# Raw images loaded in both layouts; token norm and forward transform merged into one stage

### What is the reference?

```python
def _gn(v, G=32, eps=1e-5):
    B_, H_, W_, C_ = v.shape
    g = v.reshape(B_, H_, W_, G, C_ // G)
    m = jnp.mean(g, axis=(1, 2, 4), keepdims=True)
    s = jnp.var(g, axis=(1, 2, 4), keepdims=True)
    return ((g - m) / jnp.sqrt(s + eps)).reshape(v.shape)
...
x = x + _L0_conv_ref(_gn(x), ...)
...
def instance_norm(x, g, b):
    mu = jnp.mean(x, axis=(-2, -1), keepdims=True)
    var = jnp.var(x, axis=(-2, -1), keepdims=True)
    return (x - mu) * jax.lax.rsqrt(var + EPS) * g[:, None, None] + b[:, None, None]
...
tokens = x.reshape(b * t, 1, H, W)
tokens_norm = instance_norm(tokens, norm1_g, norm1_b)
k = fno_layer(tokens_norm, key_w, key_skip_w, key_skip_b, (Hs, Ws))
...
xft = jnp.fft.rfftn(x, axes=(-2, -1), norm='forward')
```

### Which lines change?

The scratch tensor and its round trip are gone. The sync queue loads the raw input twice: 32 groups of 4 images with image rows as partitions into 15 slots, and, between groups 3 and 12, the four quarters of images_a. TensorE transforms the raw groups at once, while VectorE takes the statistics of each quarter (128 calls of 128 elements in place of 32 of 512). The group norm's mean is subtracted and its factor multiplied in place on the transformed half (half33), in four chunks on ScalarE, and the second transform follows the chunks. The token's own statistics come from the group sums. images_a is normalized later, 16 groups by VectorE beside the second transform and 16 by ScalarE in stage_weights. Both transforms stay in f32.

```diff
@@ -43,6 +43,7 @@
 LOWT = 4
 HC = 34
 GRP = 4
+SLOTS = 15
 NG = NI // GRP
 UN = 4
 TRIPLES = (NI + 2) // 3
@@ -227,15 +228,20 @@
         m.colsH = sb(l0, "cols_high", [P, P], F16)[0:FM]
         m.colsL = sb(l0, "cols_low", [P, P], F16)[0:FM]
         m.unity = sb(l0, "unity", [P, P])[:, :]
+        norms = sb(l0, "norms", [P, 160])
+        m.norms = [norms[:, 32 * i:32 * i + 32] for i in range(5)]
+        m.rstd, m.back = m.norms[3], m.norms[4]
         m.ust = shared[:, :].rearrange("p (s t w) -> p s t w", s=2, t=GRP)
         m.tmp = m.modes[:, :, 0:GRP * NW]
     b = m.b[:, :, :].rearrange("p a b -> p (a b)")
     m.half33 = b[:, 0:P * FQ].rearrange("p (t x) -> p t x", t=P)
...
+    m.threes = m.coef.rearrange("p x y -> p (x y)")[:, 0:3 * P]
+    m.three = m.threes.rearrange("p (j h) -> p j h", j=3)[0:3 * FM]
     m.square = m.a[:, :, :].rearrange("p a b -> p (a b)")[:, 0:FM * FM]
     m.spreadc, m.shift, m.row8 = m.turned[:, 1408:1536], m.turned[:, 1536:1664], m.turned[0:1, 1664:1792]
...
+    m.slots = b[:, 8448:8448 + SLOTS * GRP * NW].rearrange("p (s t w) -> p s t w", s=SLOTS, t=GRP)
+    m.wide = m.mixw.rearrange("p r k c -> p (r k c)")[:, 0:2 * P]
     m.prod = b[:, 0:8192].rearrange("p (k h t) -> p k h t", k=4, h=HEADS)
     m.hg = b[:, 8448:8448 + FQ * FQ]
     m.probT = b[:, 8448:10496].rearrange("p (h t) -> p h t", h=HEADS)
@@ -320,22 +326,39 @@
...
+def stage_tokens(nc, held, m, ins, const):
+    s = semaphores(nc, held, "tokens", "dft tables x0 x1 x2 x3 weights cleared scalars v sums averaged added rooted split "
+                                       "first copied spread picked fixed high second evicted")
+    slot = [nc.alloc_semaphore(f"tokens_slot_{i}") for i in range(SLOTS)]
+    held.extend(slot)
+    arrived = [s.x0, s.x1, s.x2, s.x3]
     x = ins['x'].rearrange("b t h w -> (b t) h w")
+    cols = ins['x'].rearrange("b t h w -> h (b t) w")
     Q = NH // 4
     nt = m.keep.shape[1]
+    convs = ['query', 'key', 'value', 'proj']
+    work = m.modes.rearrange("p c m -> p (c m)")
+    gs = work[:, 0:768].rearrange("p (q g k) -> p q g k", q=4, g=32)
+    total, dev = work[:, 768:800], work[:, 800:1056].rearrange("p (g q e) -> p g q e", g=32, q=4)
+    inside, mean, var, rstd, _ = m.norms
+    wide = m.wide
+    ready, shift = wide[:, 0:P], wide[:, P:2 * P]
+    sq = wide[:, 0:2 * P].rearrange("p (g q e) -> p g q e", g=32, q=4)
+    per = 6
+    rounds = FQ // per
+    chunks = [(0, 6), (6, 18), (18, 42), (42, 66)]
     with nc.Block() as block:
         @block.sync
         def _(sp):
...
+            for g in range(NG):
+                if g >= SLOTS:
+                    sp.wait_ge(s.first, g - SLOTS + 1)
+                sp.dma_start(m.slots[:, g % SLOTS], cols[:, g * GRP:g * GRP + GRP, :]).then_inc(slot[g % SLOTS], 16)
+                if g in (3, 6, 9, 12):
+                    q = g // 3 - 1
+                    sp.dma_start(m.a[:, q * Q:q * Q + Q, :], x[:, q * Q:q * Q + Q, :]).then_inc(arrived[q], 16)
         @block.gpsimd
         def _(pool):
@@ -352,99 +375,155 @@
         @block.scalar
         def _(act):
+            def scalar(i):
+                src = ins[SCALARS[i]]
+                if len(src.shape) == 2:
+                    src = src.rearrange("a b -> (a b)")
+                act.dma_start(m.sc[:, i:i + 1], src.partition_broadcast(P)).then_inc(s.scalars, 16)
+            def conv(i):
...
+            act.dma_start(m.dft, const[:, nt:nt + FQ]).then_inc(s.dft, 16)
             act.dma_start(m.keep[:, :], const[:, 0:nt]).then_inc(s.tables, 16)
...
+            act.dma_start(m.tab[:, FQ:], const[:, nt + FQ:nt + m.tab.shape[1]]).then_inc(s.tables, 16)
+            act.dma_start(m.threes, const[:, nt + m.tab.shape[1]:]).then_inc(s.tables, 16)
             act.wait_ge(s.cleared, 1)
             with nc.allow_non_contiguous_dma(reason="skip weights and biases, a few numbers"):
...
+                for g in range(NG):
+                    act.wait_ge(s.first, g + 1)
+                    act.copy(m.half33[:, g * GRP:g * GRP + GRP, :],
+                             m.ps[g % 4][:, 0:GRP * FQ].rearrange("p (t x) -> p t x", t=GRP)).then_inc(s.copied, 1)
+                    if g < len(SCALARS):
+                        scalar(g)
+                    elif g < len(SCALARS) + len(convs):
+                        conv(g - len(SCALARS))
+                    if g == 28:
+                        act.wait_ge(s.added, 1)
+                        act.activation(rstd, var, ACT.Sqrt).then_inc(s.rooted, 1)
+                    if g == 30:
+                        act.wait_ge(s.added, 2)
+                        act.activation(m.col[:, 4:5], m.col[:, 3:4], ACT.Sqrt).then_inc(s.rooted, 1)
+            act.wait_ge(s.fixed, 1)
+            for lo, hi in chunks:
+                for b in range(NB):
+                    t = slice(NT * b, NT * b + NT)
+                    e = act.activation(m.half33[:, t, lo:hi], m.half33[:, t, lo:hi], ACT.Copy, scale=m.col[:, 16 + b:17 + b])
+                e.then_inc(s.high, 1)
+            for r in range(rounds):
+                act.wait_ge(s.second, r + 1)
             act.wait_ge(s.tables, 48)
             act.wait_ge(s.weights, 16 * 8)
             act.wait_ge(s.scalars, 16 * (len(SCALARS) + 7))
         @block.tensor
         def _(pe):
...
+            pe.wait_ge(s.dft, 16)
+            for g in range(NG):
+                pe.wait_ge(slot[g % SLOTS], 16 * (g // SLOTS + 1))
+                reached(pe, s.copied, g - 3)
+                for j in range(GRP):
+                    mm = pe.matmul(m.ps[g % 4][:, j * FQ:j * FQ + FQ], m.slots[:, g % SLOTS, j, :], m.dft,
+                                   start=True, stop=True)
+                mm.then_inc(s.first, 1)
+                if g == 25:
+                    pe.wait_ge(s.tables, 48)
+                    pe.wait_ge(s.sums, 1)
+                    pe.matmul(m.ps[4][:, 0:32], m.batch, total, start=True, stop=True).then_inc(s.averaged, 1)
+                if g == 27:
+                    pe.wait_ge(s.sums, 2)
+                    pe.matmul(m.ps[5][:, 0:32], m.batch, var, start=True, stop=True).then_inc(s.averaged, 1)
+            pe.wait_ge(s.spread, 1)
+            pe.matmul(m.ps[6][:, 0:NB], ready, m.ident[:, 0:P:NT], start=True, stop=True)
+            pe.matmul(m.ps[6][:, NB:2 * NB], shift, m.ident[:, 0:P:NT], start=True, stop=True).then_inc(s.picked, 1)
+            begins = [lo for lo, _ in chunks]
+            for k in range(FQ):
+                r, j = divmod(k, per)
+                if k in begins:
+                    pe.wait_ge(s.high, begins.index(k) + 1)
+                if j == 0:
+                    reached(pe, s.evicted, r - 3)
+                o = m.ps[4 + r % 4][:, j * FQ:j * FQ + FQ]
+                mm = pe.matmul(o, m.half33[:, :, k], m.dft, start=True, stop=True)
+                if j == per - 1:
+                    mm.then_inc(s.second, 1)
         @block.vector
         def _(vec):
             c = Chain(vec, s.v)
...
+            pairs = gs.rearrange("p q g (e k) -> p g q e k", e=2)
+            for q in range(4):
+                vec.wait_ge(arrived[q], 16)
+                for g in range(32):
+                    e = vec.bn_stats(gs[:, q, g, :], m.a[:, q * Q:q * Q + Q, g * 4:g * 4 + 4])
+            c.step(e)
+            vec.tensor_reduce(total, pairs[:, :, :, :, 1], AX.XY, ALU.add).then_inc(s.sums, 1)
+            c.step(vec.tensor_reduce(inside, pairs[:, :, :, :, 2], AX.XY, ALU.add))
             vec.wait_ge(s.averaged, 1)
...
+            c.step(vec.tensor_scalar(mean, m.ps[4][:, 0:32], 0.125, None, ALU.mult))
+            c.step(vec.tensor_tensor(dev, pairs[:, :, :, :, 1], over(over(mean, 2, 4), 3, 2), ALU.subtract))
             c.step(vec.tensor_tensor(sq, dev, dev, ALU.mult))
...
+            c.step(vec.tensor_reduce(var, sq, AX.XY, ALU.add))
+            c.step(vec.tensor_scalar(var, var, 0.125, None, ALU.mult))
+            vec.scalar_tensor_tensor(out=var, in0=inside, scalar=1.0 / 512, in1=var, op0=ALU.mult, op1=ALU.add)\
                 .then_inc(s.sums, 1)
             vec.wait_ge(s.averaged, 2)
...
+            vec.tensor_scalar(var, m.ps[5][:, 0:32], EPS, None, ALU.add).then_inc(s.added, 1)
             vec.wait_ge(s.rooted, 1)
             c.step(vec.reciprocal(rstd, rstd))
...
+            vec.tensor_copy(ready.rearrange("p (g k) -> p g k", k=4), over(rstd, 2, 4))
+            vec.tensor_copy(shift.rearrange("p (g k) -> p g k", k=4), over(mean, 2, 4)).then_inc(s.spread, 1)
+            own = dev.rearrange("p g q e -> p g (q e)")
+            c.step(vec.tensor_tensor(own, own, over(rstd, 2, 8), ALU.mult))
+            c.step(vec.tensor_tensor(total, rstd, rstd, ALU.mult))
+            c.step(vec.tensor_tensor(inside, inside, total, ALU.mult))
+            flat = dev.rearrange("p g q e -> p (g q e)")
+            vec.tensor_reduce(m.col[:, 6:7], inside, AX.X, ALU.add)
+            c.step(vec.tensor_reduce(m.col[:, 2:3], flat, AX.X, ALU.add))
```

(118 more changed lines are left out.)

### What did one profiled run look like?

The page is one execution under the profiler, slowest core; times in us unless marked ns, Lnnn a source line. Parts: engine busy times, 40 slices in busy tenths (PEclk is TensorE's granted clock), DMA queues, the critical chain, the costliest instruction groups (busy, mean ns, idle before and its releaser), DMA issues. The chain is left out here.

```text
span 2535.3 us, 31323 instructions
## 1 busy us (share of the span) xinstructions
PE 2124.5 (84%) x10424; PEld 1094.0 (43%) x10424; DVE 1962.8 (77%) x3489; ACT 1700.1 (67%) x2438; POOL 615.5 (24%) x752
## 2 busy tenths in 40 slices
PE   0495857498549999999999999999999999856778
PEld 0492323276224444444444444444444444323332
DVE  4417579886887888888888888888888888767776
ACT  0113451564746888888888888888888888757676
POOL 0002462153252012102202211210200000025678
PEclk9997876555569999999999999999999999978899
DMA  4510142500000000000000000000000000000001
GB/s 154 215 50 1 67 125 84 142 1 1 0 6 1 1 1 1 1 1 1 1 1 1 1 1 1 1 1 1 1 1 1 1 1 1 2 16 26 30 30 43
DMA packets 80688, 64.10 MB, mean 25 GB/s; under 512 B 11139, under 2 KB 78595, under 8 KB 78996
## 3 DMA queue, kind: packets, MB, share of 16 engines
q1 hardware_dynamic: 75476, 60.77, 7.5%
q10 hardware_dynamic: 5056, 1.38, 0.2%
HBM read 36.91 MB, written 25.17 MB: 24 GB/s over the span
## 5 line engine op out<-in xcount | busy, mean ns | idle before, releaser
L1847 ACT ACTIVATE inner<-banks,key_bias,scales 128x1024 f32<-128x1024 f32 x512 | 617.0, 1205 | 211.4 <-PE banks L1720 206.2
L1969 DVE TENSOR_TENSOR weights_low<-weights,weights_high 128x1024 f16<-128x1024 f32 x512 | 674.6, 1317 | 17.0
L1854 ACT ACTIVATE weights<-inner 128x1024 f32<-128x1024 f32 x512 | 541.0, 1057 | 16.1 <-DVE weights_low L1969 0.3
L1965 DVE CAST weights_high<-weights 128x1024 f16<-128x1024 f32 x512 | 371.5, 726 | 181.5 <-ACT weights L1854 167.5
L1720 PE MATMUL banks<-queries_high,keys_high 128*128 128x512 f16 x1024 | 304.8, 379 | 0.7 <-ACT inner L1847 0.7
L1735 PE MATMUL banks<-weights_low,tokens_high 128*128 128x512 f16 x1024 | 304.8, 379 | 0.0
L1720 PE MATMUL banks<-queries_low,keys_high 128*128 128x512 f16 x1024 | 304.7, 379 | 0.0
L1735 PE MATMUL banks<-weights_high,tokens_low 128*128 128x512 f16 x1024 | 304.7, 379 | 0.0
L1735 PE MATMUL banks<-weights_high,tokens_high 128*128 128x512 f16 x1024 | 304.7, 379 | 0.0
L1720 PE MATMUL banks<-queries_high,keys_low 128*128 128x512 f16 x1024 | 304.7, 379 | 0.0
L2043 POOL CAST sums_high<-sums 128x512 f16<-128x512 f32 x32 | 39.4, 1231 | 1090.5 <-ACT sums L1837 1072.6
(11 more groups left out here) (547 smaller groups left out, 3385.4 us busy)
## 6 DMA issues: line engine op xcount, KB each, us to landing
images_a<-in_x SPq DMA_DIRECT2D x4, 2048.0 KB, 16.6
tokens_scratch<-images_a SPq DMA_DIRECT2D x4, 2048.0 KB, 13.0
images_b<-tokens_scratch SPq DMA_DIRECT2D x32, 256.0 KB, 2.7
mixed_scratch<-images_a SPq DMA_DIRECT2D x4, 2048.0 KB, 6.4
result<-group_result SPq DMA_DIRECT2D x32, 256.0 KB, 2.3
images_b<-mixed_scratch SPq DMA_DIRECT2D x10, 768.0 KB, 4.8
images_a<-in_x SPq DMA_DIRECT2D x10, 768.0 KB, 9.2
mixer_weights<-in_L_conv_mixer_w SPq DMA_DIRECT2D x4, 272.0 KB, 6.4
```

Source lines behind the costliest of these rows:

```text
L1847: act.activation(m.inner[:, t % 2, :], m.pair[t % 2], ACT.Exp, scale=m.fs[:, 1:2], bias=m.kb[:, c // QN % 2, k:k + 1]).then_inc(s.inner, 1)
L1854: act.activation(m.wt[:, t % 2, :], m.inner[:, t % 2, :], ACT.Exp).then_inc(s.outer, 1)
L1965: vec.tensor_copy(m.wH[:, t % DEEP, :], m.wt[:, t % 2, :]).then_inc(s.high, 1)
L1969: vec.tensor_tensor(m.wL[:, t % DEEP, :], m.wt[:, t % 2, :], m.wH[:, t % DEEP, :], ALU.subtract)\
```

### How long did it take before?

| what | value |
|---|---|
| device time, median of 3 | 2538.82 us |
| profiled execution | 2537.08 us, span 2535.3 us |
| busy share of the span | PE 84%, DVE 77%, ACT 67%, POOL 24% |
| the stretch 0 to 97 us (load, norm, store) | PE busy 1.41 us, DVE 57.78 us |
| 97 to 152 us (first transforms) | PE busy 54.72 us, ACT 11.88 us, DVE 0 |
| 152 to 186 us (second transforms) | PE busy 32.36 us, DVE 6.52 us |
| stage_weights, 211.25 to 222.4 us | DVE alone, small operations |

### Did it help?

The edit saved 2.9% of the run time.

The kernel after the change takes 2463.57 us (median of 4 runs, 2462.15 to 2464.01) against 2538.05 us before: 74.5 us less, a ratio of 0.9706 with a 95% interval of 0.9689 to 0.9723. The profiled execution took 2462.15 us, its span is 2460.4 us.

What follows compares the result with a forecast made beforehand. The prediction took the head as a strict chain, one resource at a time, moving the end one for one: 2538.8 - 73 + 1 = 2467 us, range 2450 to 2484.

Steps and rivals of the forecast that it cites:

- 73 us for this step: Head of the program, up to stage_modes: it would start near 113 us instead of 185.8, 73 us earlier.
- the store, the second load's wait and the second pass: Head, between first load and first transforms: all three were said to leave the strict chain; no separate sizes given.
- The starvation: First transforms during the loads: TensorE lacks data until about 38 us, so they end near 71 us instead of 63.
- The estimate of 34 us for the loads: Early loads: four quarters at 377 GB/s and the first 13 groups at about 290 GB/s need about 34 us.
- Hidden work: Late normalization: VectorE's 16 groups fit beside the second transforms, ScalarE's 16 in stage_weights; 1 us allowed.
- the way to a slower kernel: Both transforms: full clock before, half after broken-up work; 87 us more, 2554 us; chance of slower 0.02.
- The doubt: Both transforms: probably at half clock already, as weight loads take 333 ns, like 331 ns in a stretch granted 0.50.
- both of its prices: Clock of both transforms: 87 us more if they fell to half, up to 20 us saved if they reached full.

### Why was the prediction right?

**The main cause.** The first transforms start at 4.2 us instead of 96.8, because they read raw images and wait neither for the group norm nor for the stage behind it. The next stage, which needs their result, starts at 112.5 us instead of 185.8: 73.3 of the 74.5 us. The prediction said 73 us for this step and 2467 us in all; 2463.6 was measured. The stages from there to the end were 1.6 us shorter in sum (spans 2535.3 and 2460.4 us); what shortened them is not shown.

**Two parts of it, told apart.** With TensorE made to wait for the group statistics, all else of the change kept, the kernel took 2490.8 us. So 26 to 29 us come from transforming beside loads and statistics (25.7 by the start of the next stage, 27 to 29 by the times), and 45 to 48 us from work that no longer stands ahead of the transforms (45.2 against the 2535.9 us of the kernel before, 47.6 by the start of the next stage). In the trace before that work is mainly the normalization in place (52.3 to 69.4 us), the second pass of statistics with what follows it (70.0 to 93.4) and the reload until its first rows are there (to 96.8), with the store beside the second pass.

**What of that was really on the chain.** The prediction let "the store, the second load's wait and the second pass" leave the chain, as if each had a price. The store and the second pass ran side by side. Without the store and with the reload taken straight from the input, the kernel before took 2536.8 us against 2535.9: nothing. Without the second pass alone it took 2531.7, about 4 us less. Without both it took 2514.2, 22 us less by the medians. So the scratch traffic alone cost nothing while VectorE's second pass ended the stage, and it was the limit once that pass was gone: the two had to go together.

**The starvation, mis-sized.** The prediction had TensorE start at about 8 us, lose 8 us to missing data, work without a break from 38 us on and end its first transforms near 71. It started at 4.2, was idle 14.2 us between its groups, worked without a break from 41.9 and ended at 75.5. The estimate of 34 us for the loads counted 11.8 MB. Up to 42 us the DMA engines moved 13.97 MB: 1.2 MB of tables and small weights on the other queue and 1.0 MB of later groups were moving too. At the 354 GB/s measured from 4 to 42 us, these 2.2 MB are 6 us, more than the 4 us that were missed.

**The total, and luck.** The next stage began at 112.5 us, 113 forecast, which is closer than the parts. The first transforms ended 4.5 us later than forecast; from there to the second ones it took 3.5 us and not 6, the second ones took 32.4 us and not 33, and from their end to the next stage it was 1.1 us and not 3. That these errors cancelled was luck; the mechanism was not.

**Hidden work.** The prediction allowed 1 us for the late normalization. VectorE's 16 groups (7.4 us) ran beside the second transforms. ScalarE's 16 took 11.4 us beside VectorE's 11.1 us, and the two stages concerned took 37.1 us together, before and after. ScalarE ended 0.3 us after VectorE, and the next stage began 0.53 us after VectorE's end where it had been 0.50: there was no room left, and more groups on ScalarE would probably have shown, which no run tried.

**The clock, and the way to a slower kernel.** The prediction feared 87 us more if both transforms had run at full clock before and fell to half, and doubted it from weight loads of 333 ns, like those of a stretch granted 0.50. The doubt came out right. Eight 512-column matmuls were put between the two transforms: the kernel took 2469.2 us, and the weight load of the small matmul behind the first transforms took 190 ns, where it takes 333 without them. So the first transforms ended at half clock (1.2 GHz), although the row of the granted clock reads 1.00 there. The second transforms of that run began at full clock (granted 1.00 until 87.9 us, matmuls of 407 ns) and went on at half (0.50, 449 ns); in the kernels before and after they take 449 ns too. The first transforms of the kernel before have the same loads of 333 ns and matmuls of 421 ns as those after it.

The ground of the doubt and both of its prices were weaker than they looked. The weight loads of the second transforms took 341 ns at either level and followed each other at the same pace, 8 in 1.7 us. So for their 32.4 us no run shows anything to lose or to gain by the clock. The first transforms were never seen at full clock, so neither the rest of the 87 us nor the 20 us that a full clock was to save is shown by any run.

The Trainium skill, "TensorE: Matmul & The Clock Gate", Part 1, says that the throttled state is the default and that activity releases it. The dense matmuls agree (0.34 to 0.19 us), but the first transforms kept TensorE busy for 33 us without a gap and ended at half clock (333 ns, against 190), and there the measurement decides.

### What carries over to other kernels?

Ask of each wait whether what it waits for can be applied later: a scale per partition and a mean that touches one frequency commute with a linear transform, so the transform need not wait for the statistics. When two paths end a stage within a few microseconds of each other, price them together, for taking out one shows little. When loads are pulled ahead to overlap with work, count every byte in the queue ahead of the last one needed, tables too.

### What did the runs show of the hardware?

A granted clock of 1.00 in the first stretch of a trace was not to be believed. In the run with dense matmuls it was shown as 1.00 while one weight load went from 0.34 us (at 76.98 us) to 0.19 (at 77.77); in the kernel after, the second transforms were shown at 1.00 with matmuls of 449 ns, which is what they took at a granted 0.50 in the run with dense matmuls, against 407 ns at 1.00.

The duration of one repeated instruction can tell the level where the clock's row does not, but not every instruction does. The 128x128 f32 weight load of one small matmul took 333 ns at half clock and 190 at full; the loads of the second transforms, of the same size, took 341 ns at both, and the transforms went at the same pace at both. Why is not shown. Compare the same instruction in the same place, and check on one run that it changes with the level.

The first transforms, 66 columns to a matmul and an f32 weight load for each, kept TensorE busy for 33 us without a gap and ended at half clock. During the eight 512-column matmuls behind them the clock rose (loads of 0.34, then 0.19 us). TensorE was then idle for 2.4 us, and 1.7 us into the second transforms the granted clock fell to 0.50.

In place and strided by 128 elements, the normalization of 4 columns took 547 ns on VectorE (7.4 us for 16, one every 463 ns) and 798 ns on ScalarE (11.4 us for 16, one every 712 ns).
